# A product of two weight matrices accumulated in two parts, and sixteen tile turnings taken from TensorE to the DMAs, in a two-layer kernel on eight cores

## The chip, the cores and the metric

The kernel runs on all 8 cores of one Trainium2 chip, one batch row of 2048 x 1024 on each, with no traffic between cores. The metric is the device time of the slowest core in microseconds. The host only transposes some of the weights. PE is TensorE, DVE is VectorE, ACT is ScalarE, POOL is GpSimd, SP is the engine that issues most of the DMAs.

## What is computed

```python
xn = layernorm(x)
# layer 0: out = (scores * weights) @ (xn Wv^T) Wo^T * out_scale, weights from a decay per row
decay = sigmoid(xn @ Wd^T + bd)
x = x + L0_attn(xn, Wq, Wk, Wv, Wo, decay) + (xn @ int4(kernel) + bias + (xn @ a) @ b)
xn = layernorm(x)
# layer 1: gated recurrent read (decay gamma), then an FFN with weights rounded to -1, 0, 1
x = x + L1_attn(xn, W_write, W_read) + relu(xn @ q(W1)^T + b1) @ q(W2)^T + b2
```

The kernel folds Wv and Wo into one matrix, Wvo = Wv^T (WoT) x out_scale, so that values and output projection are one product: V = xn Wvo.

## The kernel before, in words

Each engine has a queue written out by hand (`Queue`): instructions run in the order in which they are appended, each behind semaphore waits for the tokens it names. DMAs sit in the queue of the engine that issues them, so a DMA whose wait is not met holds every later one of that queue. PSUM is a ring of eight banks (`take`), and the first matmul of a group waits for the bank's last reader (`freed`).

**Start.** POOL issues sixteen DMAs, Wv and WoT by eight row blocks k of 128 rows (L262 on), cast from f32 to bf16 on the way. PE (L339 to L347) walks k from 0 to 7 with, for each k, eight matmuls into eight banks: the left column half of Wvo, paced by the landing of block k. ACT scales and stores the eight banks (L349). Then `vo_second(dc)` (L353) makes the right half as eight groups of eight matmuls, one bank each, also stored by ACT. Between these groups layer 0's rows are prepared. x comes in 16 chunks of 128 rows. `ln0_a` takes the statistics of a chunk (two BN_STATS, L281 and L282, one aggregate, L283, then Ln and Exp on ACT, L285 and L286). `ln0_b` normalizes it into one of two buffers xna (L293), takes the decay's logit with one DVE instruction that multiplies by Wd and sums (L380), and issues the load of chunk c+4. `ln0_c` turns the chunk: eight PE transposes of 128 x 128 (L304), one copy by ACT into XN (L319). The four first x loads wait for the landing of block 6 of WoT (`gate`, L368).

**V.** For c = 0 to 15: `ln0_a(c+4)`, `ln0_b(c+3)`, `ln0_c(c+2)`, `vproj(c, Wvo)`, the last being 16 matmuls of 512 columns and two ACT casts into V (L334). POOL issues four loads of Wq and Wk as soon as the last `vo_second` group is done. After that come Wp = W_write^T W_read^T (XR buffers) and G from Wq and Wk.

**The blocks.** For each j of 4 blocks of 512 rows: `scores0`, then four `out0(c)` (attention and FFN of layer 0, residual, and layer 1's LayerNorm on DVE: L679, L281 to L283, L686, L687, L293), `gproj(j+1)`, four `vproj(c, Wp)`, `scores1`, four `pv1`. The chunk that `out0(c)` normalized is turned on PE by `turn1`, one `out0` later (the last of a block behind `gproj`, in block 3 behind the second `vproj`), and copied into XN by DVE (chunk 15 by ACT). In blocks 0 to 2, `stat_unit` (L575) sums |W| of the FFN weights on ACT, through loads on SP. From block 2 on, `quant_unit` quantizes 64 tiles of W1 and W2 on DVE, two instructions each (L772, L778), each from a tile loaded by SP into one of four, later more, stage buffers: 14 units in block 2, the others from block 3's first `vproj` on. The load of a unit waits only for its buffer.

**FFN.** `ffn1` of 32 groups per block, then for block 0 `out1(m)`, which reads W2's tiles as they are quantized (`w2_tok`).

Of the kernel before, what the change touches and what calls it, by code (L numbers as in the profile page):

```python
# [7 lines left out]
F32 = mybir.dt.float32  # L8
# [61 lines left out]
class Chan:  # L70
# [8 lines left out]
    def dma(self, q, dst, src, *after, **kw):  # L79
        self.count += 16  # L80
        q.prog.append((after, lambda e: e.dma_start(dst, src, **kw), self.sem, 16))  # L81
        return (self.sem, self.count)


def build_nc():
# [36 lines left out]
    def chan(name):  # L122
        return Chan(nc, ctx, name)
# [26 lines left out]
    wdr = PF[:, 0:1024]  # L150
    wdj = P[:, 6144:7168]
    aTs = xnat[0:16, 0:1024]
# [143 lines left out]

    def ln_turn(h, tok):

        n = h[0]
        o = xna[n % 2]  # L300
        b = take()
        t = None
        for dc in range(NC8):
            fn = (lambda p, dc=dc: p.transpose(pbB[b][:, dc * 128:(dc + 1) * 128],  # L304
                                               o[:, dc * 128:(dc + 1) * 128], ident[:, :]))
# [6 lines left out]
        nat_free[n % 2] = (t,)  # L312
        return b, t

    XN3 = XN.ap().rearrange("p (a c) -> p a c", a=NC8)

    def ln_land(bt, c, eng):
        b, t = bt
        tok = eng.do(lambda v: (v.copy if eng is act else v.tensor_copy)(  # L319
            XN3[:, :, PAD + 128 * c:PAD + 128 * c + 128],  # L320
            pbB[b].rearrange("p (a c) -> p a c", a=NC8)), t, t_z)
        freed[b] = tok
        return tok

# [12 lines left out]

    banks = [take() for _ in range(8)]
    vo_done = [None] * 8  # L339
    for k in range(8):  # L340
        for dc in range(8):
            fn = (lambda t, k=k, dc=dc: t.matmul(
                pb[banks[dc]][:, :], R[0][:, k * 1024 + dc * 128:k * 1024 + (dc + 1) * 128],
                R[1][:, k * 1024:k * 1024 + 512], start=(k == 0), stop=(k == 7)))
            if k == 7:
                vo_done[dc] = pe.do(fn, t_v[k], t_o[k])
            else:  # L347
                pe.quiet(fn, t_v[k], t_o[k])
    wvo_tok = [None] * 16  # L349
    for dc in range(8):  # L350
        wvo_tok[2 * dc] = ev_act_scale(Wvo[:, dc * 1024:dc * 1024 + 512], banks[dc], osc, vo_done[dc], t_small)

    def vo_second(dc):  # L353
        b = take()
        tok = group(b, [(R[0][:, k * 1024 + dc * 128:k * 1024 + (dc + 1) * 128],
                         R[1][:, k * 1024 + 512:k * 1024 + 1024]) for k in range(8)])
        wvo_tok[2 * dc + 1] = ev_act_scale(Wvo[:, dc * 1024 + 512:dc * 1024 + 1024], b, osc, tok)
        return tok

# [15 lines left out]
    def ln0_b(c):  # L375
        nrm[c] = ln_norm(h0[c], xr[c % 4])
        xr_free[c % 4] = nrm[c]

        o = xna[h0[c][0] % 2]
        lgt[c] = dve.do(lambda v: v.scalar_tensor_tensor(  # L380
            wdj, o, 1.0, wdr, ALU.mult, ALU.mult, accum_out=logit[:, c:c + 1]),
            wd_tok[0], nrm[c], lgt[c - 1] if c else None)
        if c + 4 < NCH:
            x_load(c + 4)

    def ln0_c(c):
        bt = ln_turn(h0[c], nrm[c])
        nat_free[h0[c][0] % 2] += (lgt[c],)
        xn_tok[c] = ln_land(bt, c, act)

# [10 lines left out]
    for dc in range(8):  # L401
        t_vo2 = vo_second(dc)
        if dc == 1:
            ln0_a(0)
        if dc == 2:
            ln0_a(1)
            ln0_b(0)
        if dc == 3:
            ln0_a(2)
            ln0_b(1)  # L410
        if dc == 5:
            ln0_c(0)
# [397 lines left out]
    for j in range(NT):  # L810
# [347 lines left out]
```

How the kernel before makes its waits and increments, by code:

```python
    def emit(self, eng):  # L55
        seen = {}
        for after, fn, sem, inc in self.prog:
            for tok in after:
                if tok is None:
                    continue
                s, v = tok
                if seen.get(s.name, 0) < v:
                    seen[s.name] = v
                    eng.wait_ge(s, v)
            inst = fn(eng)
            if inst is not None and inc:
                inst.then_inc(sem, inc)
```

## Time and profile before

| | us |
|---|---|
| median of 3 runs | 1013.49 (1012.96 to 1013.58) |
| the profiled execution, its time | 1013.08 |
| its span on the slowest core (core 6) | 1011.3 |
| spans of the eight cores | 1007.4 to 1011.3 |
| PE busy | 982.6 (97%) |
| DVE, ACT, POOL busy | 492.0, 316.2, 112.6 |
| granted TensorE clock, mean of each core | 0.998 to 1.000 |

A row of the timeline has the start in us from the span's first instruction, the duration, the engine, the line, the operation, out<-in with partitions x elements, and in brackets the idle time before it with what ended it. Rows that follow at once are merged (x8). L227 is the matmul of the helper `group`, L81 the helper of every DMA, L64 the helper's wait. A matmul row's duration includes the latency of its last one; the pace is read from start to start. PEclk is the granted TensorE clock in tenths or as a share of full speed.

### The profile page before, as it was taken

What the parts mean: (1) busy time and instruction counts of PE and PEld (TensorE: products, weight loads), DVE (VectorE), ACT (ScalarE), POOL (GpSimd) and SP (SyncE); (2) the same over time, 40 slices, a digit from 0 to 9 for tenths busy, and PEclk for the clock granted to TensorE, in tenths of its full rate; (3) what the DMA queues carried; (4) which work ended last, traced back from release to release, by engine and by line L of the source; (5) the groups of instructions that cost most, each with busy time, mean ns of one, the idle gap of its engine ahead of it and who ended that gap; (6) DMA issues with size and microseconds to landing.
All of it is one profiled execution on the core that took longest, in us unless ns stands there. A gap on an engine that the chain in (4) does not pass through costs nothing.

```text
span 1011.3 us, 13104 instructions; the slowest of 8 cores (1007.4 to 1011.3 us)
## 1 busy us (share of the span) xinstructions
PE 982.6 (97%) x4737; PEld 456.5 (45%) x4816; DVE 492.0 (49%) x678; ACT 316.2 (31%) x546; POOL 112.6 (11%) x101
## 2 busy tenths in 40 slices
PE   4899999999999999999899999999999999999998
PEld 1445444444454444444444444444444444444443
DVE  0588016544154324538779999657526201620073
ACT  0556432515774774240030024101330143003400
POOL 3100000026113403330330000000000000000000
PEclk9999999999999999999999999999999999999999
DMA  9999742066686776143606697622002200120011
GB/s 136 197 232 228 115 119 94 1 188 179 215 245 233 227 240 221 50 138 113 221 7 189 205 329 252 217 83 73 1 1 79 88 1 1 45 81 1 1 42 43
DMA packets 41649, 129.74 MB, mean 128 GB/s; under 512 B 4562, under 2 KB 4946, under 8 KB 41586
## 3 DMA queue, kind: packets, MB, share of 16 engines
q1 hardware_dynamic: 30034, 99.37, 31.4%
q0 software_dynamic: 11264, 29.43, 12.9%
q8 instruction: 40, 0.66, 0.3%
q14 instruction: 23, 0.19, 0.1%
q10 hardware_dynamic: 288, 0.10, 0.0%
HBM read 124.75 MB, written 16.78 MB: 140 GB/s over the span
## 4 chain that ended last, share of the span: by engine, by line
PE 88%; DMA 6%; DVE 3%; issue 2%; POOL 1%; ACT 0%; SPq 0%; DVEq 0%; ACTq 0%; POOLq 0%
PE pb L227 76%; PE pb L671 10%; DMA R<-WoT 2%; DMA R<-kern 2%; PE pb L304 1%; DMA P<-Wd 1%; DMA XR<-x 1%; POOL R L81 1%; DVE R L521 0%; PE pb L528 0%; DVE R L522 0%; SPq L81 0%; DVE R L610 0%; ACT R L334 0%; DMA col<-bnc 0%
## 5 line engine op out<-in xcount | busy, mean ns | idle before, releaser
L227 PE MATMUL pb<-XN,R 128*128 128x512 bf16 x1253 | 275.7, 379 | 1.4
L227 PEld LDWEIGHTS pb<-XN,R 128*128 128x128 fp8e4 (+1 forms) x1280 | 125.1, 98 | 150.3
L892 ACT ACTIVATE V<-pb,smallS 128x512 bf16<-128x512 f32 x128 | 88.0, 688 | 335.2 <-PE pb L227 335.2
L227 PE MATMUL pb<-R,XN 128*128 128x512 bf16 (+3 forms) x561 | 117.9, 361 | 1.4 <-ACT R L334 0.5
L976 DVE TENSOR_TENSOR P<-V 128x2048 bf16<-128x2048 bf16 x24 | 28.5, 1219 | 141.8 <-ACT V L892 141.8
L227 PE MATMUL pb<-R,P 128*128 128x512 fp8e4 x384 | 83.9, 379 | 0.0
L227 PEld LDWEIGHTS pb<-R,XN 128*128 128x128 bf16 x576 | 53.8, 98 | 58.3 <-issue 4.4
L575 ACT ACTIVATE R<-R 128x1024 f32<-128x1024 f32 x64 | 67.1, 1050 | 15.5 <-DMA R<-W1T 9.4
L1005 DVE TENSOR_TENSOR R<-pb,R 128x512 f32<-128x512 f32 x60 | 39.5, 688 | 64.1 <-PE pb L227 64.1
L227 PE MATMUL pb<-R 128*128 128x512 bf16 x314 | 69.2, 379 | 1.1 <-ACT R L329 0.8
L671 PE MATMUL pb<-V,P 128*128 128x512 bf16 x268 | 64.4, 380 | 3.4 <-DVE P L628 3.0
L671 PE MATMUL pb<-R,XN 128*128 128x512 bf16 x248 | 61.4, 386 | 0.4
L227 PE MATMUL pb<-XN 128*128 128x512 bf16 (+3 forms) x316 | 59.3, 347 | 0.2
L227 PE MATMUL pb<-V,P 128*128 128x512 bf16 x265 | 58.7, 379 | 0.4
L227 PEld LDWEIGHTS pb<-R,P 128*128 128x128 bf16 x384 | 37.6, 98 | 45.3
L227 PE MATMUL pb<-XR,XN 128*128 128x512 bf16 x249 | 55.2, 379 | 0.4
L227 PE MATMUL pb<-R,V 128*128 128x512 fp8e4 x256 | 55.4, 379 | 0.0
L227 PEld LDWEIGHTS pb<-R 128*128 128x128 bf16 x320 | 31.2, 98 | 38.5 <-issue 1.2
L679 DVE TENSOR_TENSOR R<-pb,R 128x512 f32<-128x512 f32 x32 | 21.8, 688 | 53.3 <-PE pb L671 41.7
L690 POOL TENSOR_TENSOR R<-R,b2r 128x1024 f32<-128x1024 f32 x16 | 38.5, 2407 | 72.5 <-ACT R L689 69.4
L334 ACT CAST V<-pb 128x512 bf16<-128x512 f32 x64 | 36.0, 588 | 28.3 <-PE pb L227 27.8
L227 PEld LDWEIGHTS pb<-XN 128*128 128x128 bf16 x320 | 30.3, 98 | 29.8
(107 smaller groups left out, 932.3 us busy)
## 6 DMA issues: line engine op xcount, KB each, us to landing
R<-W1T SPq DMA_DIRECT2D x64, 512.0 KB, 5.2
R<-W2T SPq DMA_DIRECT2D x44, 512.0 KB, 5.9
XR<-W2T SPq DMA_DIRECT2D x20, 512.0 KB, 5.2
XR<-x SPq DMA_DIRECT2D x16, 512.0 KB, 8.8
R<-x POOLq DMA_DIRECT2D x16, 512.0 KB, 10.9
res_d<-R POOLq DMA_DIRECT2D x16, 512.0 KB, 7.2
R<-res_d SPq DMA_DIRECT2D x16, 512.0 KB, 4.2
out<-R SPq DMA_DIRECT2D x32, 256.0 KB, 2.1
```

The lines of the kernel that those rows point to most:

```text
L81: q.prog.append((after, lambda e: e.dma_start(dst, src, **kw), self.sem, 16))
L227: t.matmul(o, lhs, rhs, start=f, stop=l))
L304: fn = (lambda p, dc=dc: p.transpose(pbB[b][:, dc * 128:(dc + 1) * 128], o[:, dc * 128:(dc + 1) * 128], ident[:, :]))
L334: t = act.do(lambda s: s.copy(o, pb[b][:, 0:n]), tok, *after)
L575: st_used[k] = act.do(lambda s, k=k, u=u: s.activation(st_slot[k], st_slot[k], AF.Abs, accum_out=wsum[:, u:u + 1]), st_land[u], t_ldb[2])
L671: t.matmul(pb[bs[hf]][:, :], lhs, rhs, start=f, stop=l))
L679: t = dve.do(lambda v, hf=hf: v.tensor_tensor(buf[:, hf * 512:hf * 512 + 512], pb[bs[hf]][:, :], buf[:, hf * 512:hf * 512 + 512], ALU.add) ...
L690: b2_tok[c] = pool.do(lambda g: g.tensor_add(buf, buf, b2r[:, :]), tr, t_b2)
L892: t = act.do(lambda s: s.activation(hid(fc), pb[b][:, :], AF.Relu, bias=small[:, S_B1 + fc:S_B1 + fc + 1]), tok)
L976: d_tok[k] = dve.do(lambda v: v.tensor_tensor(dst, Hv[:, x[0], x[1]], Hv[:, y[0], y[1]], ALU.subtract), h_tok[15] if k == "6" else h_tok[3 ...
L1005: done[blk] = dve.do(lambda v, blk=blk, op=op: v.tensor_tensor(r[blk], r[blk] if op == ALU.subtract else pb[b][:, :], pb[b][:, :] if op == ...
```

## The change

It has four parts. (1) Layer 1's sixteen chunks are turned by a DMA transpose each, issued by SP inside `out0(c)` right behind the normalization; `turn1`, its PE transposes and its copies are gone. Layer 0's turning stays on PE, with ACT's copy. (2) Wvo is made with K in two parts. While the row blocks load, PE makes both column halves from blocks 0 to 2 (KS = 3), and ACT and DVE in turn store these sixteen scaled partial sums in f32 in V's space, so that the first stores of V (L334) now wait for the last Wvo tile. Then it does blocks 3 to 7, left half with k outermost, right half group by group, and DVE alone adds each result to its partial sum (`vo_last`, one SCALAR_TENSOR_TENSOR that reads PSUM and the f32 partial). (3) Layer 0's decay logits: the product with Wd is a POOL TENSOR_TENSOR into one of three f32 buffers, the sum an ACT pass with an accumulator (`ln0_d`). (4) Times of loads: x chunk 0 waits for block 5 of WoT, chunk 1 for block 6 (before, all waited for block 6), and Wq and Wk are issued by POOL behind `vproj(8)` and `vproj(10)`.

```diff
+    def turn(self, q, dst, src, *after):
+        self.count += 16
+        q.prog.append((after, lambda e: e.dma_start_transpose(dst, src), self.sem, 16))
+        return (self.sem, self.count)
...
+    def ln_turn(h, tok, c):
+
+        a = h[0] % 2
+        xn_tok[c] = ch_tr[a].turn(sp, XN3[:, :, PAD + 128 * c:PAD + 128 * c + 128], xna[a], tok)
+        nat_free[a] = (xn_tok[c],)
...
+    def vo_outer(ks):
+
+        banks = [take() for _ in range(8)]
+        done = [None] * 8
+        for k in ks:
+            for dc in range(8):
+                f, l = k == ks[0], k == ks[-1]
+                fn = (lambda t, k=k, dc=dc, f=f, l=l: t.matmul(
+                    pb[banks[dc]][:, :], vo_lhs(k, dc), vo_rhs(k, 0), start=f, stop=l))
...
+    def vo_last(dc, hf, b, tok):
+        src = VF[:, (2 * dc + hf) * 512:(2 * dc + hf) * 512 + 512]
+        t = dve.do(lambda v: v.scalar_tensor_tensor(
+            Wvo[:, dc * 1024 + hf * 512:dc * 1024 + hf * 512 + 512], pb[b][:, :], osc, src,
+            ALU.mult, ALU.add), tok, vo_part[dc, hf])
+        freed[b] = wvo_tok[2 * dc + hf] = t
+
+    bs, ts = vo_outer(range(KS))
     for dc in range(8):
...
+        vo_keep(dc, 0, bs[dc], ts[dc])
+    for dc in range(8):
+        vo_keep(dc, 1, *vo_one(dc, range(KS)))
+    bs, ts = vo_outer(range(KS, 8))
+    for dc in range(8):
+        vo_last(dc, 0, bs[dc], ts[dc])
...
-        gate = t_o[6] if c == 0 else None
+        gate = t_o[5 + c] if c < 2 else None
...
-        lgt[c] = dve.do(lambda v: v.scalar_tensor_tensor(
-            wdj, o, 1.0, wdr, ALU.mult, ALU.mult, accum_out=logit[:, c:c + 1]),
-            wd_tok[0], nrm[c], lgt[c - 1] if c else None)
+        wd_p[c] = pool.do(lambda g: g.tensor_tensor(wdp[c % 3], o, wdr, ALU.mult),
+                          wd_tok[0], nrm[c], lgt[c - 3] if c > 2 else None)
...
+    def ln0_d(c):
+        lgt[c] = act.do(lambda s: s.activation(wdp[c % 3], wdp[c % 3], AF.Copy,
+                                               accum_out=logit[:, c:c + 1]), wd_p[c])
...
     for dc in range(8):
-        t_vo2 = vo_second(dc)
+        b, t_vo2 = vo_one(dc, range(KS, 8))
+        vo_last(dc, 1, b, t_vo2)
         if dc == 1:
             ln0_a(0)
...
         t_vp = vproj(c, Wvo, wvo_tok)
...
+        if c in (8, 10):
+            k = c // 2 - 4
...
-        ln1_open.append((c, h, tn))
+        ln_turn(h, tn, c)
...
-            if m > 0:
-                turn1()
```

The order of the chunks' steps among the right-half groups is kept: `ln0_a(0)` behind group 1, `ln0_a(1)` and `ln0_b(0)` behind 2, `ln0_a(2)` and `ln0_b(1)` behind 3, `ln0_c(0)` behind 5, `ln0_a(3)` and `ln0_b(2)` behind 6, then `ln0_c(1)`; `ln0_c(2)` stands ahead of `vproj(0)`.

## Rows read from the trace of the kernel before

**Rows 1.** First line and part 1 of the page
```profile
span 1011.3 us, 13104 instructions; the slowest of 8 cores (1007.4 to 1011.3 us)
...
PE 982.6 (97%) x4737; PEld 456.5 (45%) x4816; DVE 492.0 (49%) x678; ACT 316.2 (31%) x546; POOL 112.6 (11%) x101
```

**Rows 2.** What TensorE waited for (total us, times, longest)
```profile
PE pb L342 <- DMA R<-WoT: 15.5, 8, 9.1
```

**Rows 3.** PE in time, 25 to 62 us (start, took, what, idle before)
```profile
25.34 1.89 PE L342 MATMUL pb<-R 128*128 128x512 bf16 x8 [1.26 <-DMA R<-WoT]
...
31.04 1.89 PE L342 MATMUL pb<-R 128*128 128x512 bf16 x8 [0.59 <-DMA R<-WoT]
...
49.20 3.40 PE L227 MATMUL pb<-R,XN 128*128 128x512 bf16 x15
...
57.46 3.62 PE L227 MATMUL pb<-R,XN 128*128 128x512 bf16 x15
```

**Rows 4.** ACT in order of time, 31 to 72 us
```profile
31.56 1.28 ACT L329 ACT_TABLE_LOAD   x1 [31.56 <-PE pb L342]
```

**Rows 5.** DVE in order of time, 540 to 560 us
```profile
541.46 1.40 DVE L714 SCALAR_TENSOR_TENSOR P<-pb,col,CV 128x512 bf16<-128x512 f32 x2
542.78 0.74 DVE L772 TENSOR_SCALAR A<-R,col 128x1024 fp8e4<-128x1024 f32 x1
```

**Rows 6.** DVE in order of time, 31 to 62 us
```profile
42.35 0.69 DVE L281 BATCH_NORM_STATS2 col<-XR 128x6 f32<-128x512 f32 x1
...
43.87 0.79 DVE L293 TENSOR_SCALAR xnat<-XR,col 128x1024 bf16<-128x1024 f32 x1
```

**Rows 7.** Stretches: length, PE, PEld, DVE, ACT, POOL, PEclk, DMA, GB/s
```profile
57.01:100.12 43.11, 42.75 (x259) 22.01 (x266) 37.66 (x65) 27.07 (x55) 0.53 (x1) 1.00 1.04 231
...
500.00:527.00 27.00, 24.52 (x121) 11.25 (x124) 18.73 (x39) 6.74 (x13) 7.39 (x4) 0.94 0.01 1
527.00:647.00 120.00, 119.42 (x564) 55.52 (x574) 113.62 (x126) 28.04 (x42) 5.35 (x5) 1.00 0.77 242
```

**Rows 8.** PE in order of time, 500 to 535 us
```profile
501.37 0.84 PE L671 MATMUL pb<-V,P 128*128 128x512 bf16 x2 [2.69 <-DVE P L628]
...
502.93 3.35 PE L671 MATMUL pb<-R,XN 128*128 128x512 bf16 x8
...
521.57 0.61 PE L304 MATMUL pb<-identS,xnat 128*128 128x128 bf16 x8 [0.58 <-DVE xnat L293]
522.01 7.07 PE L227 MATMUL pb<-XR,XN 128*128 128x512 bf16 x32
```

**Rows 9.** Groups of instructions by line, the whole span
```profile
L575 ACT ACTIVATE R<-R 128x1024 f32<-128x1024 f32 x64 | 67.1, 1050 | 15.5 <-DMA R<-W1T 9.4 <-DMA R<-W2T 6.1
...
L647 POOL TENSOR_TENSOR R<-R 128x1024 f32<-128x1024 f32 x16 | 39.0, 2450 | 23.8 <-DMA R<-x 23.8
...
L575 ACT ACTIVATION_READ_ACCUMULATOR R<-R 128x1 f32 x64 | 12.0, 188 | 0.0
...
L319 DVE COPY XN<-pb 128x1024 bf16<-128x1024 bf16 x15 | 10.3, 684 | 28.5 <-PE pb L304 28.5
```

**Rows 10.** DVE in order of time, 490 to 535 us
```profile
525.71 0.80 DVE L293 TENSOR_SCALAR xnat<-R,col 128x1024 bf16<-128x1024 f32 x1
...
527.03 0.74 DVE L772 TENSOR_SCALAR A<-R,col 128x1024 fp8e4<-128x1024 f32 x1
...
529.07 2.65 DVE L772 TENSOR_SCALAR A8b<-R,col 128x1024 fp8e4<-128x1024 f32 x1
```

**Rows 11.** POOL in order of time, 480 to 535 us
```profile
527.99 3.18 POOL L690 TENSOR_TENSOR R<-R,b2r 128x1024 f32<-128x1024 f32 x1 [2.73 <-ACT R L689]
```

**Rows 12.** DMA issues (last column: median us to landing)
```profile
R<-W1T SPq DMA_DIRECT2D x64, 512.0 KB, 5.2
...
identS<-ident ACTq DMA_DIRECT2D x1, 32.0 KB, 3.0
```

**Rows 13.** DVE in order of time around 647 us
```profile
648.87 0.69 DVE L920 TENSOR_TENSOR R<-pb,R 128x512 f32<-128x512 f32 x1 [1.72 <-PE pb L227]
```

More of the change, by code:

```diff
@@ L106, in build_nc @@
     b2_in = din("b2", [1, D])
+    ident_in = din("ident", [128, 128], BF16)
     small_in = din("small", [128, S_N])
@@ L150, in build_nc @@
     wdr = PF[:, 0:1024]
-    wdj = P[:, 6144:7168]
+    wdp = [PF[:, 1024 * k:1024 * k + 1024] for k in range(1, 4)]
     aTs = xnat[0:16, 0:1024]
@@ L295, in ln_norm, with ln_turn_pe @@
         return tok
-    def ln_turn(h, tok):
-        n = h[0]
-        o = xna[n % 2]
+    XN3 = XN.ap().rearrange("p (a c) -> p a c", a=NC8)
+    ch_tr = [chan(f"tr{k}") for k in range(2)]
+    def ln_turn_pe(h, tok, c):
+        a = h[0] % 2
         b = take()
@@ L304, in ln_turn @@
             fn = (lambda p, dc=dc: p.transpose(pbB[b][:, dc * 128:(dc + 1) * 128],
-                                               o[:, dc * 128:(dc + 1) * 128], ident[:, :]))
+                                               xna[a][:, dc * 128:(dc + 1) * 128], ident[:, :]))
             if dc == 0:
@@ L311, in ln_turn @@
                 t = pe.do(fn)
[L312 to L319, printed above, removed]
+        nat_free[a] += (t,)
+        freed[b] = xn_tok[c] = act.do(lambda s: s.copy(
             XN3[:, :, PAD + 128 * c:PAD + 128 * c + 128],
             pbB[b].rearrange("p (a c) -> p a c", a=NC8)), t, t_z)
-        freed[b] = tok
-        return tok
+    def ln_turn(h, tok, c):
+        a = h[0] % 2
+        xn_tok[c] = ch_tr[a].turn(sp, XN3[:, :, PAD + 128 * c:PAD + 128 * c + 128], xna[a], tok)
+        nat_free[a] = (xn_tok[c],)
     Wvo = R[2]
@@ L336, in ev_act @@
         return t
[L338 to L348, printed above, removed]
@@ L349, in build_nc @@
-    wvo_tok = [None] * 16
-    for dc in range(8):
[L351 to L358, printed above, removed]
+    KS = 3
@@ new lines, in build_nc, with vo_lhs, vo_rhs @@
+    VF = V.ap().bitcast(F32)
+    wvo_tok = [None] * 16
+    vo_part = {}
+    def vo_lhs(k, dc):
+        return R[0][:, k * 1024 + dc * 128:k * 1024 + (dc + 1) * 128]
+    def vo_rhs(k, hf):
+        return R[1][:, k * 1024 + hf * 512:k * 1024 + hf * 512 + 512]
+    def vo_outer(ks):
[6 more added lines that the diff above has]
+                    pb[banks[dc]][:, :], vo_lhs(k, dc), vo_rhs(k, 0), start=f, stop=l))
+                toks = (t_v[k], t_o[k]) + ((freed[banks[dc]],) if f else ())
+                if l:
+                    done[dc] = pe.do(fn, *toks)
+                else:
+                    pe.quiet(fn, *toks)
+        return banks, done
@@ new lines, in vo_one, with vo_keep @@
+    def vo_one(dc, ks):
+        b = take()
+        return b, group(b, [(vo_lhs(k, dc), vo_rhs(k, 1), t_v[k], t_o[k]) for k in ks])
+    def vo_keep(dc, hf, b, tok):
+        dst = VF[:, (2 * dc + hf) * 512:(2 * dc + hf) * 512 + 512]
+        if dc % 2 == 0:
+            t = act.do(lambda s: s.activation(dst, pb[b][:, :], AF.Copy, scale=osc), tok, t_small)
+        else:
+            t = dve.do(lambda v: v.tensor_scalar(dst, pb[b][:, :], osc, None, ALU.mult), tok, t_small)
+        freed[b] = vo_part[dc, hf] = t
@@ L365, in build_nc @@
     wd_tok = [None]
+    wd_p = [None] * NCH
     def x_load(c):
-        gate = t_o[6] if c == 0 else None
+        gate = t_o[5 + c] if c < 2 else None
         x_tok[c] = ch_x[c % 4].dma(sp, xr[c % 4], bass.AP(x_in.tensor, c * 128 * D, [[D, 128], [1, D]]),
@@ L379, in ln0_b @@
         o = xna[h0[c][0] % 2]
[L380 to L382 removed]
+        wd_p[c] = pool.do(lambda g: g.tensor_tensor(wdp[c % 3], o, wdr, ALU.mult),
+                          wd_tok[0], nrm[c], lgt[c - 3] if c > 2 else None)
+        nat_free[h0[c][0] % 2] = (wd_p[c],)
         if c + 4 < NCH:
@@ L386, in ln0_c @@
     def ln0_c(c):
-        bt = ln_turn(h0[c], nrm[c])
-        nat_free[h0[c][0] % 2] += (lgt[c],)
-        xn_tok[c] = ln_land(bt, c, act)
+        ln_turn_pe(h0[c], nrm[c], c)
+    def ln0_d(c):
+        lgt[c] = act.do(lambda s: s.activation(wdp[c % 3], wdp[c % 3], AF.Copy,
+                                               accum_out=logit[:, c:c + 1]), wd_p[c])
     for c in range(4):
@@ L415, in build_nc @@
             ln0_b(2)
-    ln0_c(1)
     vtok = [[None, None] for _ in range(NCH)]
@@ L427, in vproj @@
             tok = group(b, prs)
-            vtok[c][hf] = ev_act(V[:, c * 1024 + hf * 512:c * 1024 + hf * 512 + 512], b, tok)
+            vtok[c][hf] = ev_act(V[:, c * 1024 + hf * 512:c * 1024 + hf * 512 + 512], b, tok, wvo_tok[15])
         return tok
+    ln0_c(1)
     for c in range(NCH):
+        ln0_d(c)
         if c + 4 < NCH:
@@ L438, in build_nc @@
         t_vp = vproj(c, Wvo, wvo_tok)
-    for k in range(2):
-        t_q.append(ch_w[4 + k].dma(pool, R[0][:, k * 4096:(k + 1) * 4096], rows(Wq, 4 * k, 4), t_vo2))
-        t_k.append(ch_w[6 + k].dma(pool, R[1][:, k * 4096:(k + 1) * 4096], rows(Wk, 4 * k, 4)))
+        if c in (8, 10):
+            k = c // 2 - 4
+            t_q.append(ch_w[4 + k].dma(pool, R[0][:, k * 4096:(k + 1) * 4096], rows(Wq, 4 * k, 4), t_vo2))
+            t_k.append(ch_w[6 + k].dma(pool, R[1][:, k * 4096:(k + 1) * 4096], rows(Wk, 4 * k, 4)))
     t_a = ch_c[4].dma(pool, aTs, aT_in, *nat_free[0])
@@ L848, in build_nc @@
         for m in range(4):
-            if j == 3 and m == 2:
-                turn1()
             t_v1 = vproj(4 * j + m, Wp, wp_tok)
```

7 lines of the change are left out of this document (removed).

## The prediction

> **What bounds the kernel now.** First the page's top: TensorE is busy for 982.6 of 1011.3 us [rows 1], so a change pays only by taking matmul time away or by filling its gaps. The waits of PE come next: the one long wait is at L342, 15.5 us for Wv and WoT to land [rows 2]. PE in order of time shows where the start ends: k block 5 is worked on at 25.34, the last at 31.04, so a block comes each 2.85 us and takes 1.89 us of matmuls; the first V group starts at 49.20 and chunk 2's at 57.46 [rows 3]. From there on PE has hardly a gap: 42.75 of the 43.11 us behind 57.01 are busy, and 119.42 of 120 between 527 and 647 [rows 7]. One gap is left at 501.37, of 2.69 us, behind which eight matmuls take 3.35 us where eight take 1.89 elsewhere, and the granted clock over that stretch is 0.94 [rows 3, 7, 8]. So the kernel is bound by TensorE, but for the loading at the start.
>
> Three parts of the change touch PE's time: the turnings in layer 1, the product in two parts, and what DVE and SP do differently around both.
>
> **Turnings of layer 1.** A turning holds PE from 521.57 to 522.01, so 0.44 us [rows 8]; sixteen are 7.0 us. The one at 521.57 also waited 0.58 us for DVE's normalization. All of it lies on the path of a full engine: -7.6 us. Fifteen DVE copies of 0.684 us go too [rows 9], off the path except as below.
>
> **What the turning DMA brings.** No row shows a transposing DMA. Its price has two sides: how long it holds SP's queue (from one ordinary issue, about half a microsecond, to one for each of eight column blocks, 4 us), and how long until it lands. The smallest nearby DMA, 32 KB, took 3.0 us, a 512 KB load 5.2 us [rows 12]; 256 KB between SBUF addresses lies between these if the turning runs at a plain copy's pace, and far above if it goes by small pieces. I take 1.5 us of queue and 5 us to land, because both near rows say so, and keep 7 us each and more for the range. In blocks 0 to 2 the last chunk's landing is covered by `gproj` (64 matmuls) and three V groups. The tight place is chunk 15: only three `vproj` of 16 matmuls lie ahead of its own. Before, its normalization ended at 526.5 [rows 10]. Each of the three copies of L319 ahead of it in DVE's chain goes, 2.0 us, so 524.5. PE starts `vproj(12)` at 522.01 less the turnings of 12, 13 and 14 and the 0.58, so at 520.1, and needs chunk 15 three times 3.45 us later, at 530.5. That leaves 6.0 us: enough at my value.
>
> The skill speaks against it in one place: the page "VectorE: DVE Perf Modes", section "The three transpose paths", gives 1309 ns for a 128 x 128 turning by DMA; eight blocks one behind another would be an estimated 10.5 us, and by that the sum below would come out some 15 us higher. Against that, "DMA: Bandwidth & Descriptors", section "Latency and other measured facts", gives 261 GB/s for a transposing DMA, an estimated 1 us for 256 KB and its fixed part, and no wait at all. No trace here shows either.
>
> **SP's queue behind the turnings.** This is the side effect that costs. SP issues in order. Before, the loads for the first units of block 3 were issued long ahead: nothing moved from 500 to 527 (1 GB/s), and yet DVE's unit at 527.03 had its data without a wait [rows 7, 10]. Now these loads stand behind the DMAs that turn 12 to 15, and each of those waits for its normalization. So the first load goes out at 524.5 + 1.5 and lands 5.2 us later [rows 12], at 531.2: DVE starts 4.2 us later than at 527.03. One loss goes away: the unit at 529.07 took 2.65 us instead of 0.74 while POOL's addition of 527.99 ran [rows 10, 11]; that addition now ends earlier. So 2.3 us later, while PE is 2.3 us earlier (0.44 for chunk 15 included): 4.6 us of relative lateness. DVE is busy 113.62 of the 120 us that follow [rows 7], so some 2 us of idle time can be eaten; and the last unit had 1.7 us in hand before `out1(0)`'s end [rows 13], about 1.2 before its last matmul. That leaves +1.4 us of PE waiting at `out1(0)`; from 0.4 with a cheap issue to 4.3 with the dear one.
>
> **Wvo in two parts.** The early work fits: 48 matmuls for blocks 0 to 2 and then 32 for 3 to 6 at 0.216 us (1.89 less the last one's latency, over eight) are 17.3 us in all, against some 22 us of loading. Behind the last block stay 8 + 40 matmuls instead of 8 + 64, so PE alone could be 24 x 0.216 = 5.2 us earlier. But DVE decides. All sixteen additions run on DVE behind the last block. The form is that of L714, PSUM and f32 SBUF into bf16: two at 541.46, the next instruction at 542.78, so 0.66 us each [rows 5]. Statistics of a chunk take 43.87 - 42.35 = 1.52 us, a normalization 0.8 [rows 6]. `vproj(0)` is behind `ln0_c(2)`, which needs the third normalization, and ahead of it DVE's queue has 15 additions (9.9), four statistics (6.1) and three normalizations (2.4): 18.4 us without a pause. They start when the last block's first result is there, before at 31.56 [rows 4]. The earlier load of x chunk 0 shares the DMAs with blocks 6 and 7; it is half the bytes of a block, so it costs them 0 to 1.4 us, and I take 1.0. So 32.6 + 18.4 = 51.0, the turning, and `vproj(0)` at 51.4: **2.2 us later** than at 49.20. DVE's logit pass (L380) is gone afterwards, so PE goes at its own pace, 43.11 / 11 = 3.92 us a chunk [rows 7]; before, the first two took 8.26. That gives back 0.4: +1.8 us.
>
> PE now idles some 3 us ahead of turning 0 and 4 us ahead of turning 2. The idle time of 2.69 us at 501.37 was followed by half speed (1.2 GHz instead of 2.4), 1.5 us lost on eight matmuls [rows 8]. After turning 2 that falls on `vproj(0)`: +1.5, with zero as the other end.
>
> **What I cost at nothing.** POOL's product, 2.45 us by its nearest row [rows 9], is under 3.92 and starts when DVE's normalization ends; if they overlap, DVE waits, up to 2 us once at the start. ACT's sum adds 1.05 us and the read of the accumulator, 1.24 in all, to 27.07 / 11 = 2.46 us a chunk [rows 7, 9]: 3.70 of 3.92, hidden barely. The loads of Wq and Wk go out some 30 us later but are wanted only behind Wp. The sixteen early partial sums, 0.7 us each on ACT and DVE in turn, lie in the loading.
>
> **The sum.** -7.6 + 1.8 + 1.5 + 1.4 = -2.9 us. The profiled execution took 1013.08, so 1010.2; the median of the runs was 0.4 higher, and I give 1010.4. A measurement can tell about 0.2%, 2 us, from no change: faster is below 1011.5, slower above 1015.5.
>
> **Rivals.**
> - *Turnings slow, one behind another on SP's ring* (slower). Deciding point: DVE's normalizations of 12 to 15 come about 4.4 us apart; a turning that takes longer makes a queue. At 7 us each from 511.2 they end at 518.2, 525.2, 532.2 and 539.2, so `vproj(15)` waits 8.7 us and quantization is late behind it: -7.6 + 3.3 + 8.7 = +4.4, 1017.9. From about 5.9 us each the gain is gone. For it: a turning writes small pieces. Against it: 6 us of plain loads move twice the bytes. 0.22.
> - *Clock kept and units in time*: -7.6 + 1.8 = -5.8, 1007.7. For it: granted clocks of 1.000 on some cores. 0.18.
> - *The two-part product pays in full*, DVE's additions hidden: -7.6 - 5.2 + 1.0 + 1.4 = -10.4, 1003.1. It needs additions at half of 0.66 us, against rows 5. 0.06.
> - *ACT or POOL becomes the bound of layer 0*: at 0.3 us over PE's pace for twelve chunks, +3.6: 1014.0. 0.12.
> - *The split fills nothing*: if ACT's first eviction (with its table load of 1.28 us [rows 4]) holds the banks, the early halves slip past the last block, 2 us: 1012.4. 0.05.
> - The forecast as summed: 0.37, its own range 1008 to 1013.
>
> **Numbers.** Faster: 0.18 + 0.06 and some 0.27 of the forecast's 0.37, so 0.51. Slower: 0.22 and a little of the ACT case, 0.24. The same: 0.25. The range goes from 1003.5 (the full gain left out) to 1018.
>
> **What would show it.** Right: L304 with 128 transposes only; DVE back to back from the last block to the third normalization; `vproj(0)` some 2 us later than 49.20; PE idle twice ahead of it, PEclk below 1.0 there; SP waiting for L293 between 511 and 526; DVE idle for R<-W1T behind chunk 15; a PE wait for L778 in `out1(0)`. Wrong: a PE wait at a chunk's turning DMA in any `vproj`; a `vproj(0)` ahead of 49; or stat loads that land later, which would show in ACT's waits at L575.

## The result: slower by 0.45%, and the profile after

| | before | after |
|---|---|---|
| median, us | 1013.49 | 1017.94 |
| ratio, with its 95% interval | | 1.0045 [1.0032, 1.0058] |
| profiled execution, its time | 1013.08 | 1017.5 |
| its spans on the eight cores | 1007.4 to 1011.3 | 1008.2 to 1015.7 |

The forecast was 1010.4, on the other side of no change; the result lies 0.06 us inside the range's upper end. In some executions of every kernel the cores of one die run at a lower clock and the time is some per cent longer: such executions count in the medians given here, not in the ratios. The page's top, against [rows 1]:

```profile
span 1015.7 us, 12995 instructions; the slowest of 8 cores (1008.2 to 1015.7 us)
...
PE 981.0 (97%) x4611; PEld 450.6 (44%) x4688; DVE 488.1 (48%) x655; ACT 326.3 (32%) x569; POOL 146.7 (14%) x117
```

TensorE has 126 instruction records fewer, but its busy time fell by only 1.6 us although 7.0 us of turnings are gone: part of what is left ran at the lower clock. What it waits for (total us, times, longest), against [rows 2]:

```profile
PE pb L364 <- DMA R<-WoT: 12.7, 4, 8.5
PE pb L313 <- DVE xnat L300: 5.5, 2, 3.7
PE pb L233 <- DVE P L754: 2.9, 4, 1.3
PE pb L716 <- DVE P L675: 2.6, 2, 2.2
PE pb L233 <- DVE P L751: 2.1, 1, 2.1
```

The first line is the loading. The second is new: turnings in the start that wait for DVE's normalization. The P rows of L754 and L751, 5.0 us, are new too: score tiles of layer 1 that DVE gives late. L675, layer 0's score tiles, was there before (the gap at 501.37, [rows 8]).

To see where the time goes on every core, not on the slowest alone, TensorE's timeline of each core was cut at four marks. The table has the medians over the eight cores of each profiled execution, in us: A, the first matmul of the last WoT block; B, the turning of chunk 4; C, from B to `vproj(12)`; D, from there to the first matmul of `ffn1`; E, the rest; and the granted clock between 30 and 64 us.

```
kernel                    A      B       C      D       E   clock
before                31.17  57.17  462.76  64.36  424.96   1.00
after                 33.69  61.80  455.93  70.30  424.78   0.90
e1_turn_only          32.11  58.66  456.78  68.20  424.94   1.00
e2_front_only         33.86  62.27  461.45  64.37  424.76   0.93
e3_turn_early_loads   32.31  58.55  456.45  63.92  424.80   1.00
e4_gate_back          32.73  61.35  456.04  68.39  424.98   0.90
e5_after_early_loads  33.36  62.03  455.52  63.91  424.84   0.90
e6_half_adds_act_pool 31.88  61.64  455.86  63.92  424.77   0.90
e7_pe_kept_busy       33.54  60.98  453.46  63.92  424.75   1.00
e8_x_gate_alone       33.44  59.57  456.31  63.91  424.78   0.95
f1_bias_later         31.91  58.55  460.18  64.36  424.76   1.00
f2_no_adds            32.03  58.78  460.70  64.37  424.79   0.93
f3_logits_alone       32.03  58.54  461.12  64.37  424.79   1.00
f4_left_adds_pool     32.09  61.25  460.12  64.36  424.78   0.90
f5_logits_bias_later  31.77  57.92  459.73  64.37  424.76   1.00
```

After against before: +4.6 in the start, -6.8 in C, +5.9 in D, nothing in E. The forecast was +3.3, -7.2, +1.0 (+1.4 less one turning) and 0. D is the miss.

Two cautions on the table. The profile of before has an early start: e1, e3 and f1 have the start of before and reach B at 58.55 to 58.66, against 57.17. Against these three the change is 3.1 to 3.3 us late at B, not 4.6. And C spreads between the cores of one execution, by 0.9 us in f2 and by 7.0 in e8. Much of that comes from one place, DVE's second mask of block 3's score tiles, which takes 0.75 us on some cores and 2.45 to 2.92 on others (see f1). It was slow on five cores of before and on all eight of after. Compared on such cores alone, C is 463.5 and 455.9, so 7.6 us less; on the cores with a quick mask it is 461.0 in before and 453.1 in e3, 7.9 less.

**Stage D.** SP's queue (its rows: start, duration including waits, operation), core 0:

```profile
511.02 14.96 SPq L86 DMA_TRANSPOSE XN<-xnat  x4
526.03 48.85 SPq L81 DMA_DIRECT2D R<-W1T  x18
```

Four turnings, each behind its normalization, and only then the first weight load. DVE on the same core:

```profile
523.87 0.81 DVE L300 TENSOR_SCALAR xnat<-R,col 128x1024 bf16<-128x1024 f32 x1
532.93 0.76 DVE L812 TENSOR_SCALAR A<-R,col 128x1024 fp8e4<-128x1024 f32 x1 [8.26 <-DMA R<-W1T]
...
542.50 0.76 DVE L812 TENSOR_SCALAR A<-R,col 128x1024 fp8e4<-128x1024 f32 x1 [1.45 <-DMA R<-W1T]
...
545.11 0.75 DVE L812 TENSOR_SCALAR A8b<-R,col 128x1024 fp8e4<-128x1024 f32 x1 [0.66 <-DMA R<-W1T]
...
546.98 1.41 DVE L754 SCALAR_TENSOR_TENSOR P<-pb,col,CV 128x512 bf16<-128x512 f32 x2
```

Before, the unit at 527.03 had no wait ahead of it [rows 10]. It now comes 13.3 us behind the start of `vproj(12)` (532.93 less 519.64), where it came 5.0 behind it (527.03 less 522.01): 8.3 us late against TensorE, and two more waits for W1T follow. The last row shown is the first pair of score tiles, 27.3 us behind the start of `vproj(12)`. TensorE then:

```profile
519.64 13.98 PE L233 MATMUL pb<-XR,XN 128*128 128x512 bf16 x62
533.46 13.98 PE L233 MATMUL pb<-XN 128*128 128x512 bf16 x63
547.87 11.41 PE L233 MATMUL pb<-XN 128*128 128x512 bf16 x63 [0.43 <-DVE P L754]
560.57 2.32 PE L233 MATMUL pb<-V,P 128*128 128x512 bf16 x10 [1.28 <-DVE P L754]
563.74 0.38 PE L233 MATMUL pb<-V,P 128*128 128x512 bf16 x1 [0.86 <-DVE P L754]
564.40 0.38 PE L233 MATMUL pb<-V,P 128*128 128x512 bf16 x1 [0.28 <-DVE P L754]
566.86 1.86 PE L233 MATMUL pb<-V,P 128*128 128x512 bf16 x4 [2.08 <-DVE P L751]
```

`vproj` runs without a wait, the turning DMAs are in time; `scores1` and `pv1` of block 3 wait for the tiles that DVE makes between its units. The transposing DMA itself was cheap. Its row in the list of DMAs ends with the median from issue to landing:

```profile
XN<-xnat SPq DMA_TRANSPOSE x16, 3.4
```

Some of the sixteen took longer, on this core up to 8.0 us. These lie in blocks 0 to 2, where no matmul waited for one; those of chunks 12 to 15 took 3.0 to 3.4.

**The start.** TensorE on core 0, from the last block on (against [rows 3]):

```profile
33.72 2.96 PE L364 MATMUL pb<-R 128*128 128x512 bf16 x8 [3.04 <-DMA R<-WoT]
36.47 7.30 PE L233 MATMUL pb<-R 128*128 128x512 bf16 x29
45.64 0.61 PE L313 MATMUL pb<-identS,xnat 128*128 128x128 bf16 x8 [1.87 <-DVE xnat L300]
...
52.67 1.01 PE L313 MATMUL pb<-identS,xnat 128*128 128x128 bf16 x8 [3.65 <-DVE xnat L300]
53.90 5.57 PE L233 MATMUL pb<-R,XN 128*128 128x512 bf16 x15 [0.22 <-issue]
59.30 0.61 PE L313 MATMUL pb<-identS,xnat 128*128 128x128 bf16 x8
...
63.20 0.61 PE L313 MATMUL pb<-identS,xnat 128*128 128x128 bf16 x8
```

and DVE:

```profile
34.28 6.68 DVE L388 SCALAR_TENSOR_TENSOR R<-pb,smallS,V 128x512 bf16<-128x512 f32 x10 [9.64 <-PE pb L364]
...
51.71 0.81 DVE L300 TENSOR_SCALAR xnat<-XR,col 128x1024 bf16<-128x1024 f32 x1
```

DVE has no pause between 34.28 and 52.5, the end of its third normalization: 18.2 us. TensorE idles 1.87 and 3.65 us, and `vproj(0)` then takes 5.57 us where it took 3.40: 2.2 us of lower clock. Behind it a chunk comes each 3.90 us, as forecast.

### The profile page after: what moved, and what is told of

The parts are those of the page before. It is cut to its first block, busy times and chain, and to the rows that moved or that the text cites. A ratio compares the mean times of both kernels' runs of the same rounds, so it can differ in the third digit from the quotient of the medians.

```text
span 1015.7 us, 12995 instructions; the slowest of 8 cores (1008.2 to 1015.7 us)
## 1 busy us (share of the span) xinstructions
PE 981.0 (97%) x4611; PEld 450.6 (44%) x4688; DVE 488.1 (48%) x655; ACT 326.3 (32%) x569; POOL 146.7 (14%) x117
## 4 chain that ended last, share of the span: by engine, by line
PE 87%; DMA 5%; DVE 4%; issue 2%; POOL 1%; ACT 0%; SPq 0%; DVEq 0%; ACTq 0%; POOLq 0%
PE pb L233 75%; PE pb L716 11%; DMA R<-WoT 2%; DMA R<-kern 2%; DMA R<-W1T 1%; POOL R L81 1%; PE pb L313 1%; DVE R L818 1%; DVE R L388 1%; DVE R L568 0%; PE pb L575 0%; DVE R L569 0%; DVE R L657 0%; ACT R L341 0%; PE pb L364 0%
## 5 line engine op out<-in xcount | busy, mean ns | idle before, releaser
L233 PE MATMUL pb<-R,XN 128*128 128x512 bf16 (+3 forms) x561 | 120.0, 366 | 1.5 <-ACT R L341 0.5
L341 ACT CAST V<-pb 128x512 bf16<-128x512 f32 x64 | 37.0, 590 | 27.9 <-PE pb L233 27.3
```

The source lines that it names most:

```text
L233: t.matmul(o, lhs, rhs, start=f, stop=l))
L341: t = act.do(lambda s: s.copy(o, pb[b][:, 0:n]), tok, *after)
```

## The experiments

Two theories for the loss in D: the weight loads behind SP's turnings, or the turning DMAs themselves; and for the start: DVE's chain, the x gate, the clock, or the logits on POOL. Ratios are to the kernel before on the same chip, whose median was 1013.1 to 1015.1 us by the chip; the ratio decides. Line numbers differ by kernel; the operation and its operands say what a row is.

**e1, the turning DMAs alone**, added to the kernel before:

```diff
-        ln1_open.append((c, h, tn))
+        dma_turn(h, tn, c)
```

> The kernel before with one part of the change alone: layer 1's sixteen turnings by DMA, the start untouched. Theory (the start loses some 5 us, the turning gains 7 us on PE and gives most of it back because the loads of block 3's first weight tiles stand behind the turning DMAs): 1008 to 1012, about 2 us under 1013.5, DVE idle 6 to 8 us behind chunk 15's normalization for a W1T load, PE waiting 2 to 5 us for DVE in scores1 and pv1 of block 3. Rival (the turning DMAs themselves are dear, by contention with the weight loads or by the SP time of 16 x 1.25 us): 1014 to 1017 and waits in blocks 0 to 2 too. Rival (the turning is a clear gain and the whole loss is at the start): about 1006.

Measured 1014.12 us, ratio 1.0006 [0.9993, 1.0019]: not the 1008 to 1012 of the theory but the time of the rival, though without the waits in blocks 0 to 2 that the rival asked for, and with 4.4 us of TensorE waiting for DVE's score tiles behind chunk 15 on the slowest core. C is 6.0 us shorter, D 3.8 longer: much of what the turnings give is taken back behind chunk 15. DVE there:

```profile
522.74 0.80 DVE L298 TENSOR_SCALAR xnat<-R,col 128x1024 bf16<-128x1024 f32 x1
531.67 0.75 DVE L779 TENSOR_SCALAR A<-R,col 128x1024 fp8e4<-128x1024 f32 x1 [8.13 <-DMA R<-W1T]
```

**e2, the other parts alone** (the start, the logits, the load times), layer 1 turned on TensorE:

```diff
-        ln_turn(h, tn, c)
+        ln1_open.append((c, h, tn))
```

> The other parts alone: Wvo in two parts, logits on POOL and ACT, the loads' new times, with layer 1 turned by PE as before. Theory: the start is later by about 5 us on the median core and 7 on the slowest, nothing is gained behind it, so 1018 to 1021. Rival (the start is a wash and the loss comes from layer 1): 1013 to 1014.

Measured 1017.76 us, 1.0026 [1.0009, 1.0044], some 2.6 us by the ratio. D is 64.37, as before, and B is 5.1 us later than in before's profile, 3.6 to 3.7 later than in e1 and e3. So the loss in D belongs to the turning DMAs and the loss in the start to the rest.

**e3, e1 with three loads of block 3 issued ahead of the turnings.** Units 14 to 16 have their buffers free by then:

```diff
     for j in range(NT):
+        if j == 3:
+            for u in range(14, 17):
+                quant_early(u)
         for k in scores0(j):
...
-        t = ch_g[s].dma(sp, stage[s], src, stage_free[s])
+        t = early.get(u) or ch_g[s].dma(sp, stage[s], src, stage_free[s])
```

> The turning alone, and the loads of quantization units 14 to 16 issued by SP ahead of the four turning DMAs of block 3. Theory (the queue order behind the turnings is the cost): DVE no longer idle for W1T behind chunk 15, no PE wait for DVE in scores1 and pv1 of block 3, 1005.5 to 1007, the full 7.6 us of removed PE time. Rival (DVE's lateness there has another cause, such as slow landings while DMAs turn): within 1 us of the run without the early loads.

Measured 1008.94 us, **0.9938 [0.9914, 0.9961]**, the lowest ratio of the study (the intervals of e8 and f5 overlap it), though not the 1005.5 to 1007 expected. D is 63.92 on the median core, which is before's 64.36 less exactly the one turning in it. DVE:

```profile
522.24 0.81 DVE L298 TENSOR_SCALAR xnat<-R,col 128x1024 bf16<-128x1024 f32 x1
522.96 0.75 DVE L788 TENSOR_SCALAR A<-R,col 128x1024 fp8e4<-128x1024 f32 x1
...
525.01 2.65 DVE L788 TENSOR_SCALAR A8b<-R,col 128x1024 fp8e4<-128x1024 f32 x1
```

No wait behind the normalization, and even the slow unit of [rows 10] is back (2.65) and costs TensorE nothing. Same turnings, same queue; only the loads' place changed.

**e4, the change with the x gate of before:**

```diff
-        gate = t_o[5 + c] if c < 2 else None
+        gate = t_o[6] if c == 0 else None
```

> The changed kernel with one line put back: all first x loads wait for WoT's block 6 again. Theory (x chunk 0 issued some 3 us earlier took the DMAs from the last row blocks, whose landing slipped from about 31 to 33.7 us): the last block lands at 31 to 31.5 again and the time falls by 2 to 2.8 us, to 1015 to 1016. Rival (the last block is late for another reason, or the x rows then come too late and DVE waits for them instead): the last block at 33 or more, or no change in time.

Measured 1017.22 us, 1.0026 [1.0014, 1.0037], where 1015 to 1016 was expected. A is 1.0 us earlier, B 0.45: the early load of x chunk 0 delays the last block by what it was sized at. The other half is lost in DVE's chain: on four of the eight cores its second normalization takes 1.7 to 3.4 us instead of 0.79. On core 0 it started at 46.06 and took 3.40 while POOL's product ran from 46.73 to 48.91.

**e5, the whole change with e3's early loads:**

> The changed kernel, all its parts, with the loads of units 14 to 16 issued ahead of block 3's turning DMAs. Theory (the two losses are separate and add): the stretch from vproj(12) to the FFN falls from 66 to 71.5 us to 63.9, as it did with the turning alone, and the time by about 5 to 6 us to 1011.5 to 1013, level with the kernel before or a little under it. Rival (with the later start DVE is late in block 3 anyway): above 1015.

Measured 1010.14 us, 0.9968 [0.9951, 0.9984], better than the 1011.5 to 1013 expected. D is 63.91 against 70.30: 6.4 us from three loads moved in a queue. On core 0 `vproj(12)` starts and the first pair of score tiles comes at:

```profile
519.48 13.98 PE L233 MATMUL pb<-XR,XN 128*128 128x512 bf16 x64
539.51 1.41 DVE L754 SCALAR_TENSOR_TENSOR P<-pb,col,CV 128x512 bf16<-128x512 f32 x2
```

That is 20.0 us apart, 7.3 less than in the change. B stays at 62.03. The cause of the loss in D is thereby shown, with and without the new start.

**e6, e5 with the old gate and eight of the sixteen late additions taken from DVE**: ACT scales and stores the result, POOL adds the partial sum.

```diff
+        if dc % 2 == 1:
+            freed[b] = act.do(lambda s: s.activation(tmp, pb[b][:, :], AF.Copy, scale=osc), tok)
+            wvo_tok[2 * dc + hf] = pool.do(lambda g: g.tensor_tensor(
+                Wvo[:, dc * 1024 + hf * 512:dc * 1024 + hf * 512 + 512], tmp, src, ALU.add),
+                freed[b], vo_part[dc, hf])
```

> As the last, with the x gate put back and eight of the sixteen late additions (odd dc) taken from DVE: ACT stores the scaled sum in f32, POOL adds the partial. Theory (DVE's chain of 15 additions, four statistics and three normalizations sets the start): seven additions less ahead of the third normalization are 4.6 us, so it ends some 4 us earlier and turning 4 starts at 56 to 58 instead of 61 to 63; 1006 to 1009. Rival (the PE clock or the landing of Wv and WoT sets the start, or POOL's adds hold DVE's normalizations and come too late for vproj(0)): turning 4 at 60 or later, 1011 or more.

Measured 1010.08 us, 0.9965 [0.9948, 0.9981]: no gain on e5, as the rival had it. DVE's chain did become shorter at first: the second normalization starts 9.2 us into it, not 13.2 as in the change. But the third waited (core 4, DVE):

```profile
41.57 0.79 DVE L300 TENSOR_SCALAR xnat<-XR,col 128x1024 bf16<-128x1024 f32 x1
...
48.50 3.75 DVE L300 TENSOR_SCALAR xnat<-XR,col 128x1024 bf16<-128x1024 f32 x1 [3.32 <-POOL P L432]
```

and this is what POOL was doing:

```profile
41.97 0.81 POOL L81 DMA_DIRECT2D R<-Ww  x1 [3.64 <-DMA XR<-x]
...
46.22 2.17 POOL L432 TENSOR_TENSOR P<-xnat,P 128x1024 f32<-128x1024 bf16 x1
...
49.53 2.16 POOL L432 TENSOR_TENSOR P<-xnat,P 128x1024 f32<-128x1024 bf16 x1
```

The logit product that frees the buffer stands behind four DMA issues and an addition, and the normalization, once it starts, takes 3.75 us instead of 0.81 beside POOL's instructions; so it is on seven of the eight cores.

**e7, e5 with TensorE kept busy** in its two idle times, 12 and 16 matmuls whose results nothing reads:

```diff
+        for i in range({0: 12, 2: 16}.get(c, 0)):
+            pe.quiet(lambda p: p.matmul(pb[b][:, :], R[0][:, 0:128], R[1][:, 0:512], start=True, stop=True),
+                     freed[b])
```

> As the changed kernel with early loads, and PE filled with matmuls whose results are not used: 12 ahead of chunk 0's turning and 16 ahead of chunk 2's, into the bank that the turning then overwrites. Theory (the idle 2 to 3.7 us there let the clock fall, and vproj(0) took 5.6 us instead of 3.45): the clock stays at full in the first 60 us, vproj(0) takes 3.45 to 3.7 us, and the time falls by 1.5 to 2 us against the run without them. Rival (vproj(0) is slow because its operands come late): no gain, or a loss of up to 1 us.

Measured 1010.25 us, 0.9966 [0.995, 0.9981], as e5, where 1.5 to 2 us less were expected. The clock was kept, 1.00 instead of e5's 0.90 between 30 and 64 us. TensorE on core 5:

```profile
49.34 3.62 PE L313 MATMUL pb<-R 128*128 128x512 bf16 x16
53.16 0.61 PE L316 MATMUL pb<-identS,xnat 128*128 128x128 bf16 x8 [0.20 <-DVE xnat L300]
53.60 3.62 PE L233 MATMUL pb<-R,XN 128*128 128x512 bf16 x16
58.12 0.61 PE L316 MATMUL pb<-identS,xnat 128*128 128x128 bf16 x8 [0.90 <-DVE xnat L300]
```

`vproj(0)` takes 3.62 us again, and 0.90 us of the 2 us won is waited for DVE at the next turning, which had no wait in the change. DVE for its part had waited 1.86 us for that chunk of x to land (from 53.67 to 55.53), so x is the next bound there. B gains 1.05 us, which the time does not show; the ratios' intervals are wider than that.

**e8, e3 with the new x gates**, the reverse of e4:

> The kernel with turning DMAs and early loads but the old start, and the new x gates alone (chunk 0 behind WoT's block 5, chunk 1 behind block 6). Theory (the earlier x load delays the last row block by up to 2.7 us): the last block lands 1.5 to 2.7 us later than with the old gate and, as the start is bound by PE from there, the time rises by as much, to 1008 to 1009.5 where the old gate has 1006.5. Rival (the slip of the last block in the changed kernel has another cause): no difference.

Measured 1008.96 us, 0.996 [0.9943, 0.9976], within the 1008 to 1009.5 expected. A is 1.1 us later than in e3, B 1.0: the gate's price, unhidden.

**f1, before with two bias additions of POOL moved.** In before, POOL's additions for chunks 14 and 15 fall on DVE's last score tiles of block 3, and TensorE waits for those (the gap at 501.37, [rows 8]).

```diff
-            if m == 3 and j < 3:
+            if m == 3 and j < 2:
                 resid_bias(4 * j + 6)
...
+        if j == 3:
+            resid_bias(14, p_tok[15])
+            resid_bias(15)
```

> The kernel before, and POOL's two additions of the bias for chunks 14 and 15 held until the last scores tile of block 3 is stored. Theory (DVE's mask instructions with two SBUF inputs wait for a POOL addition in flight: 2.70 us on all eight cores and 2.45 to 2.92 us on five of them, for 0.6 to 0.75; PE then waits 0.9 to 3.0 us and on most of those cores the clock falls for eight matmuls): both masks under 0.8 us on every core, no PE wait above 1 us there, the stretch from chunk 4's turning to vproj(12) at 460 us or less on every core instead of 460.9 to 465.0, and the time 2 to 4 us under 1013.5. Rival (the masks are slow of themselves, or another wait takes their place): no change.

Measured 1011.9 us, 0.9973 [0.9961, 0.9984], 2.7 us gained by an edit that removes nothing. C is 2.6 us shorter at the median, though three cores stay above the 460 us expected of all, up to 463.6. The masks are the rows of L610. DVE of the kernel before, core 1:

```profile
494.61 2.70 DVE L610 SCALAR_TENSOR_TENSOR R<-R,col 128x384 f32<-128x384 f32 x1
...
497.61 2.45 DVE L610 SCALAR_TENSOR_TENSOR R<-R,col 128x512 f32<-128x512 f32 x1
```

its POOL:

```profile
493.92 5.59 POOL L647 TENSOR_TENSOR R<-R 128x1024 f32<-128x1024 f32 x2
```

and DVE of f1 on the same core:

```profile
496.62 0.61 DVE L610 SCALAR_TENSOR_TENSOR R<-R,col 128x384 f32<-128x384 f32 x1
...
497.54 0.75 DVE L610 SCALAR_TENSOR_TENSOR R<-R,col 128x512 f32<-128x512 f32 x1
```

**f2, the new start with the sums of blocks 0 to 2 left out of Wvo**, TensorE turning, old gate: ACT stores the late sums as they are, DVE adds nothing.

```diff
-        t = dve.do(lambda v: v.scalar_tensor_tensor(
-            Wvo[:, dc * 1024 + hf * 512:dc * 1024 + hf * 512 + 512], pb[b][:, :], osc, src,
-            ALU.mult, ALU.add), tok, vo_part[dc, hf])
+        t = act.do(lambda s: s.activation(Wvo[:, dc * 1024 + hf * 512:dc * 1024 + hf * 512 + 512],
+                                          pb[b][:, :], AF.Copy, scale=osc), tok, vo_part[dc, hf])
```

> The kernel with the new start alone and the old x gate, and with the partial sums of blocks 0 to 2 left out of Wvo: ACT scales and stores the late sums, DVE adds nothing; the early matmuls and stores stay. Theory (DVE's sixteen additions take the product's gain): PE nearly without a gap from the last block on, vproj(0) at 44 to 47 instead of 53.6, no fall of the clock, turning 4 at 54 to 57 instead of 62.3, and the time 5 us or more under that of the new start, to 1009 to 1012. Rival (the x loads or ACT's longer work per chunk hold the start as much): turning 4 at 60 or later.

Measured 1017.6 us, 1.002 [1.0005, 1.0035]: too wide to tell from e2, and far from the 1009 to 1012 expected. B is 2.6 us earlier than in e4, the new start with the same gate, so the additions did hold the start, but it is not earlier than in f1 and f3, which make the product in the old way. `vproj(0)` starts at 50.0, where the expectation had 44 to 47. DVE on core 0 shows what comes next:

```profile
33.04 0.69 DVE L288 BATCH_NORM_STATS2 col<-XR 128x6 f32<-128x512 f32 x1 [8.62 <-DMA XR<-x]
...
38.81 0.81 DVE L300 TENSOR_SCALAR xnat<-XR,col 128x1024 bf16<-128x1024 f32 x1 [2.33 <-ACT col L293]
...
41.04 3.08 DVE L300 TENSOR_SCALAR xnat<-XR,col 128x1024 bf16<-128x1024 f32 x1
```

First the x rows land, then ACT's ten evictions stand ahead of its Ln and Exp (2.33), then the second normalization takes 3.08 us with POOL's product in flight. On six of the eight cores it is the third one, with 2.47 us.

**f3, before with the logits on POOL and ACT and the late Wq and Wk:**

```diff
-        lgt[c] = dve.do(lambda v: v.scalar_tensor_tensor(
+        wd_p[c] = pool.do(lambda g: g.tensor_tensor(wdp[c % 3], o, wdr, ALU.mult),
```

> The kernel before with the decay logits on POOL and ACT and the late Wq and Wk loads, Wvo made as before. Theory (these parts are hidden): turning 4 within 1 us of the old start's 57.2 and the time within 1.5 us of the kernel before. Rival (ACT's 3.7 us a chunk or POOL's product hold the start): turning 4 or the V stretch 2 us or more later, 1015.5 or more.

Measured 1013.52 us, 0.9983 [0.9971, 0.9996], some 1.7 us better or nearly nothing. This part does no harm. Nor is a gain of its own shown: B is where f1 has it, and C is 1.6 us shorter than in before, with the second mask slow on two cores where it was slow on five.

**f4, the new start, TensorE turning, old gate, and the four odd additions of the left half on ACT and POOL** (e6's edit under `hf == 0`):

> The new start with the old x gate and the left half's four odd additions taken to ACT and POOL, so that none stands behind POOL's issue of the Ww and WrT loads. Theory (in the run with eight such additions the third normalization was ready at 45.2 but waited 3.3 us for POOL's late product and then 3 more for a POOL instruction in flight): the third normalization ends at 48.5 to 49.5, vproj(0) starts near 50, turning 4 at 58.5 to 60, the time 2 to 3 us under that of the new start. Rival (POOL in DVE's way again, or the clock): vproj(0) at 52 or later.

Measured 1016.43 us, 1.0013 [1.0001, 1.0025]. B is 61.25, where 58.5 to 60 was expected and e4, with the same gate and all additions on DVE, has 61.35. Taking four additions off DVE brings nothing here; a normalization is stretched instead, the second to between 1.7 and 3.8 us on six cores, the third to 2.5 on the other two. On core 2 the second started at 43.68 and took 3.19 while POOL's product ran from 44.13 to 46.31.

**f5, f1 and f3 together on before:**

> The kernel before with two parts that each gained alone: logits on POOL and ACT with the late Wq and Wk loads, and the bias additions of chunks 14 and 15 held back. Theory (they lie in different stretches and add): ratio 0.994 to 0.997, 3 to 6 us under the kernel before. Rival (the small gain of the logits' part was the bias additions' chance hit or miss in block 3, not the start): no better than 0.9973.

Measured 1010.98 us, 0.9958 [0.9944, 0.9973]: about the product of the two, 0.9956, and within the 0.994 to 0.997 expected. Its interval touches the rival's 0.9973 and overlaps f1's, so that f3's part adds anything to f1 is likely but not shown. Moved bias additions on top of e3 were not tried.

## Why the prediction was wrong

- **Turnings off TensorE, -7.6: right.** C had to lose 7.2 and D 0.44. D shows 0.44 (e3, e5, e6, e8). C shows 6.0 to 7.2 at the medians of e1, e3, e5 and after, and 7.6 to 7.9 where cores with like masks are compared.
- **The turning DMA, 1.5 us of SP and 5 to land: too dear.** Most hold SP for 1.25 us, and the median lands in 3.4 on core 0 (3.0 for chunks 12 to 14, 3.4 for chunk 15). "The tight place is chunk 15" held, with more in hand than the 1 us assumed. The rival of slow turnings gave nearly the measured time, 1017.9. That was luck, since its mechanism did not occur: `vproj(12)` to `vproj(15)` have no wait. The Trainium skill's 1309 ns per 128 x 128 turning ("VectorE: DVE Perf Modes", "The three transpose paths"), times eight, does not hold here; its 261 GB/s for a transposing DMA ("DMA: Bandwidth & Descriptors", "Latency and other measured facts") is compatible with 3.4 us, which no run splits into parts.
- **SP's queue behind the turnings, +1.4: the step that failed**, by its size and its place. The mechanism was named rightly. But three loads went out at once, and the first took 6.9 us from its issue to its use (526.03 to 532.93), not 5.2. So the first unit was 8.3 us late against TensorE where 6.5 was forecast (4.2 and 2.3). The 1.9 us of the slow unit came back, as forecast (the second unit took 0.75), which leaves 6.4 against the forecast's 4.6; but then 2.1 us of new waits for W1T followed. And the reckoning went past the consumers on the way: it let DVE catch up until `out1(0)`, with the slack of the last unit [rows 13], though DVE's queue also holds the P tiles of `scores1` and `pv1`, behind the late units and with little slack. No wait for L778 in `out1(0)` came; TensorE lost 5.9 us before it, 6.4 against e5. With 6.4 in place of 1.4 the sum gives 1015.4, on the side of a loss; the other 2.5 us to the median are not put down to single terms, the ratio's interval being 1.3 us wide on either side. e1 with e3, and after with e5, show that the loads' place in the queue is the cause of all of it.
- **DVE's chain in the start, 18.4 us: right**, 18.2. x gate, +1.0: right (e8 1.0 to 1.1, e4 1.0 at A). From A to B the sum had +2.3 and the profiles show +2.1 (28.11 against 26.00). What made +3.3 into +4.6 is before's own profile: against e1, e3 and f1, with the same old start, B is 3.1 to 3.3 us late, and e2's ratio says 2.6 (0.9 to 4.5).
- **The clock, +1.5: right in kind.** On core 0 it cost 2.2 us in `vproj(0)`; on the median core some 0.7 against before (from `vproj(0)` to B 8.38 us against 8.07, with the 0.4 given back). e7, which kept the clock, reached B 1.05 us ahead of e5 and found a wait for DVE behind it.
- **At nothing: right in the change.** A chunk of V takes 3.90 us, and the logits and the late Wq and Wk cost nothing (f3). The overlap of POOL's product with a normalization, feared there at up to 2 us, does not touch the three normalizations ahead of `vproj(0)` in the change (0.79 to 0.81 us on all eight cores), but it does in e4, e6, f2 and f4, where x chunk 0 waits for block 6.
- **The other rivals** did not occur: the clock was not kept, ACT and POOL were no bound, and the early halves lay in the loading.
- **The 24 matmuls saved behind the last block** never paid, as forecast; f2 shows that even with DVE's additions gone x's landing, ACT's evictions and POOL's product hold the start.

## What to carry to other kernels

When a queue gets instructions that wait for late tokens, list everything behind them that was issued early before, and put those issues ahead. Follow a late unit through the consumer's own queue: the loss shows at the first result with little slack that stands behind it, not at the result that the late data is for. Before work is split to fill an idle engine, check which engine must join the parts, and what holds that point once the joining is gone.

## Of the hardware, not expected

DVE's f32 mask instructions, with two inputs in SBUF, and its TENSOR_SCALAR from f32 in SBUF took longer beside a POOL TENSOR_TENSOR. The first mask of L610 took 2.70 us on all eight cores before, and the second 2.45 to 2.92 on five, against 0.61 and 0.75 on all eight in f1; the normalization took 3.08 and 3.75 us instead of some 0.8 in f2 and e6. Not every DVE instruction was touched: in f4 on core 2 a statistic of 0.69 us (at 36.67) and an addition with one input in PSUM of 0.75 (at 36.01) ran at their usual length while POOL was busy from 33.38 to 38.34, and in before L778, with two inputs in SBUF, kept its 1.28 us (at 527.68) though POOL's addition started under it [rows 11]. TensorE waited behind the masks, and f1 gained 2.7 us. The Trainium skill ("GPSIMD Engine Reference", "Specifications") says that GpSimd's SBUF interfaces are shared with VectorE, with contention for instructions of VectorE that have two SBUF inputs or run in a mode that uses two ports. For the masks, which have two SBUF inputs, the traces agree, and add the size; which mode the normalization ran in, no trace shows. The ends of such pairs are alike: in e6 the stretched normalization ended at 52.25 and POOL's product at 51.69, in f2 at 44.12 and 43.57, in e4 at 49.46 and 48.91; and in before the slow unit ended at 531.72 and POOL's addition at 531.17 [rows 10, 11]. It is as if DVE's instruction had to wait the other one out and ended some 0.55 us behind it. That was read from such pairs and not tried by itself.

A transposing DMA of 128 x 1024 bf16 within SBUF landed in 3.0 us at best and 3.1 at the median over the eight cores of the change, about as long as the 32 KB load of [rows 12] with its 3.0. The slowest took 9.1.
